# A Relu moved from ScalarE to VectorE as a minimum, and a clamp added behind each int8 rounding

## The chip, the cores and the metric

One NeuronCore of a Trainium2 chip runs the whole program. Its engines are TensorE (PE), VectorE (DVE), ScalarE (ACT), GpSimd (POOL) and SyncE (SP), each with its own queue of instructions in a fixed order; they meet only through semaphores. The metric is the device time of one execution in microseconds (us).

## The reference

A decoder layer with three residual blocks, each closed by a layer norm. x is 4 batches of 512 tokens of 512 channels.

```
x = layernorm(x + linear_attention(x))     # 16 heads, chunks of 64 tokens
x = layernorm(x + int8_expert(x))          # one expert for each batch
x = layernorm(x + lora_experts_ffn(x))     # 8 experts, top 2, F = 1408

# attention: queries and keys after the rotation
q = elu(apply_rope(q)) + 1;  k = elu(apply_rope(k)) + 1

# expert: two linears of this form, silu(gate) * up between them
xs, ws = x / s, w * s                      # s: one factor for each channel
x_scale = max(|xs| over a row) / 127;  w_scale = max(|ws| over a row) / 127
x_q = clip(round(xs / x_scale), -127, 127)
w_q = clip(round(ws / w_scale), -127, 127)
out = x_q @ w_q.T * x_scale * w_scale.T
```

For a value v, elu(v) + 1 is max(v, 0) + exp(min(v, 0)).

## The kernel before, in words

The order on each engine is written out by hand: functions such as `exponential` or `round_rows` are called in the order in which their instructions stand in that engine's queue. A float32 product is made as three matmuls of split operands (hi x hi, lo x hi, hi x lo; lines 218 to 220).

**Attention.** A tile is 128 tokens; a batch has tiles 0 to 3. In `section(b, t)` each engine works on tile t and prepares tile t + 1: PE projects q, k, v and the gate of the next tile (128x512 each) into four PSUM banks called ring. ACT copies q and k to `qk` (line 874), POOL and DVE rotate them, and DVE adds the two halves of the rotation to `rot_a` (`rotated_sum`, line 1263), once for q and once for k. ACT then makes the exponential (`exponential`): a Relu of -rot_a into rot_b (line 901) and an Exp of -rot_b in place (line 903). DVE joins both to `feat` (`features`, line 1270). PE transposes feat, updates the state `s_ps` (line 1821), DVE masks it to `s_bd` (1277), PE makes the numerators `n_ps` (1836), and DVE divides to `att` (1286 to 1304). PE transposes att (1846), ACT takes `att_hi` (919) and DVE `att_lo` (1310), and PE makes the output. On ACT, `gate_out` (893) and `x_hi` (855, to `xT_hi`) stand behind `exponential`; POOL's `split` (718) takes `xT_lo` from xT_hi, which PE needs for the next projection.

**Expert.** The expert of batch b - 1 stands beside the attention of batch b, in the same queues: in tile 0 the channel maxima (`top`, 1361), in tile 1 the scaled tokens and their quantisation, at the end of tile 1 that of the weights, in tile 2 the first linear and its activation, in tile 3 the second linear with both quantisations. The expert of the last batch stands beside the feed-forward part. A quantisation is: `row_scale` (1404 to 1409), `round_rows` on DVE, which multiplies each of four row groups by its inverse scale and adds 1.5 x 2^23, so that the float32 sum is rounded to an integer (line 1416, in place in `scaled_x` or `scaled_w`), then `quantised` on ACT, which subtracts that constant and writes bf16 `qx` or `qw` (941), PE's transposes (1891), ACT's copies to `qxT` and `qwT` (950), and the linear (1913). The first linear has 512 channels (128x2048 values in an operand), the second 256 (128x1024).

**Last section and feed-forward part.** `last_section` is tile 3 of batch 3: no next tile, but the second linear's quantisation of expert 2 and the first preparation of the feed-forward part. Then 44 steps of it follow (4 batches of 11), each with `activation` on DVE (`swish`, `hid`, 1532 and 1538), and the last expert called from `beside(b, f, late)`.

Of the kernel before, what the change touches and what calls it, by code (L numbers as in the profile page):

```python
# [8 lines left out]
ALU = mybir.AluOpType  # L9
ACT = mybir.ActivationFunctionType  # L10
# [9 lines left out]
TT = T // P  # L20
# [9 lines left out]
QMAX = 127.0  # L30
ROUND = 1.5 * 2.0 ** 23
# [133 lines left out]
def slot(b, t, item):  # L165
    k, before = PLACES["a", b, t, item]
    return k, before, before + 1
# [43 lines left out]
def need(engine, semaphore, count):  # L211

    if count > 0:
        engine.wait_ge(semaphore, count)
# [17 lines left out]
def tile_no(b, t):  # L232
    return b * TT + t + 1
# [39 lines left out]
def decoder_layer(nc, a, out):  # L273
# [5 lines left out]
    with ExitStack() as ctx:  # L279
        def sem(name):  # L280
            return ctx.enter_context(nc.semaphore(name))

        def sems(name):
            return [sem(name + "1"), sem(name + "2")]
# [29 lines left out]
        scale = small.take("scale", [P, 2, TT])  # L314
# [66 lines left out]
        rot_a = before.take("rot_a", [P, 2 * D])  # L381
        rot_b = before.take("rot_b", [P, 2 * D])
# [58 lines left out]
        def scaled(e, i, which):  # L441

            if i and which and e == B - 1:
                return w_raw[:, :, D // 2:D]
            return (scaled_x, scaled_w)[i][:, :, 0:CHANNELS[which]]
# [23 lines left out]
        rotated = sem("rotated")  # L469
        neg_ready = sem("neg_ready")  # L470
        exp_ready = sem("exp_ready")
# [24 lines left out]
        w_scaled = sems("w_scaled")  # L496
        scale_ready = sems("scale_ready")
        shifted = sems("shifted")
        q_ready = sems("q_ready")
        silu_ready = sem("silu_ready")  # L500
        act_ready = sem("act_ready")
# [63 lines left out]
        def passed(engine, semaphores, *item):  # L565

            k, before = PLACES[item]
            engine.wait_ge(semaphores[k], before + 1)
# [275 lines left out]
        def _(act):  # L844
# [5 lines left out]
            def x_hi(b, t):  # L850
                need(act, xT_loaded[t % 2], 16 * (b * 2 + t // 2 + 1))
                if not (tile_no(b, t) <= 2):
                    k, _, done = slot(*ahead(b, t, -2), PG)
                    act.wait_ge(filled[k], done)
                act.activation(xT_hi[:, t % 2, :, :], xT_raw[:, t % 2, :, :], ACT.Copy).then_inc(xhi_ready, 1)  # L855
# [37 lines left out]
                act.activation(gate[:, :], ring[k][:, :], ACT.Tanh, scale=0.5).then_inc(drained[k], 1)  # L893

            def exponential(b, t):

                for i in range(2):
                    n = 2 * (tile_no(b, t) - 1) + i + 1
                    act.wait_ge(rotated, n)
                    half = bass.ts(i, D)  # L900
                    act.activation(rot_b[:, half], rot_a[:, half], ACT.Relu, scale=-1.0).then_inc(neg_ready, 1)
                    act.wait_ge(neg_ready, n)
                    act.activation(rot_b[:, half], rot_b[:, half], ACT.Exp, scale=-1.0).then_inc(exp_ready, 1)

            def qT_out(b, t):
                k, _, done = slot(b, t, QT)
# [25 lines left out]
                    act.activation(rows[:, i, 0:C], ring[k][:, 0:C], ACT.Copy).then_inc(drained[k], 1)  # L932

            def quantised(e, which, i):
                act.wait_ge(shifted[which], (2 * e + i + 1) * TT)
                if (e, which) == (B - 1, 1):
                    passed(act, filled, "p", 2, 0, UM0 + 2)
                    passed(act, filled, "p", 2, 0, UM0 + 3)
                for j in range(CHANNELS[which] // P // 2):
                    pair = bass.ts(j, 2 * P)  # L940
                    act.activation(q[i][:, :, pair], scaled(e, i, which)[:, :, pair], ACT.Copy, bias=-ROUND)\
                        .then_inc(q_ready[which], 1)
# [140 lines left out]
            weight_hi(3)  # L1083
            v_out(0, 0)
            exponential(0, 0)
            gate_out(0, 0)
            weight_hi(4)
# [4 lines left out]
            for b in range(B):  # L1092
                for t in range(TT):
                    which, odd_tile = divmod(t, 2)
# [3 lines left out]
                    if expert and t == 2:  # L1098
                        quantised(b - 1, 0, 1)
# [7 lines left out]
                    if expert and odd_tile and more:  # L1107
                        quantised(b - 1, which, 0)
# [9 lines left out]
                    if more:  # L1118
                        exponential(*following(b, t))
                    if expert and t == 3 and more:  # L1120
                        quantised(b - 1, 1, 1)
# [84 lines left out]
            for n in range(N_TILES):  # L1206
                b, f = divmod(n, FT)
# [16 lines left out]
        def _(dve):  # L1224
# [25 lines left out]
            def rotated_sum(b, t, i):  # L1250

                half = bass.ts(i, D)
                n = 2 * (tile_no(b, t) - 1) + i + 1
                need(dve, rot_b_ready, 2 * n)
                if i:
                    k, _, done = slot(b, t, PK)
                    dve.wait_ge(drained[k], done)
                    dve.tensor_tensor(rot_a[:, half].rearrange("p (h i) -> p h i", i=DK),
                                      qk[:, half].rearrange("p (h i) -> p h i", i=DK),
                                      ropes[:, 0, t, :].unsqueeze(1).to_broadcast([P, H, DK]), ALU.mult)\  # L1260
                        .then_inc(rot_a_ready, 1)
                need(dve, rot_a_ready, n)
                dve.tensor_tensor(rot_a[:, half], rot_a[:, half], rot_b[:, half], ALU.add).then_inc(rotated, 1)

            def features(b, t, i):

                half = bass.ts(i, D)
                dve.wait_ge(exp_ready, 2 * (tile_no(b, t) - 1) + i + 1)
                need(dve, s_updated, 2 * (tile_no(b, t) - 1))
                dve.scalar_tensor_tensor(feat[:, half], rot_a[:, half], 0.0, rot_b[:, half], ALU.max, ALU.add)\  # L1270
                    .then_inc(feat_ready, 1)
# [138 lines left out]

            def round_rows(e, which, i):


                out = scaled(e, i, which)
                for t in range(TT):
                    dve.tensor_scalar(out[:, t, :], out[:, t, :], inverse[:, i, t:t + 1], ROUND,
                                      ALU.mult, ALU.add).then_inc(shifted[which], 1)

            def linear_out(e, which, tiles=range(TT)):
                passed(dve, drained, "e", e, which, SW)  # L1420
                for t in tiles:
                    k, _, done = expert_slot(e, which, OX[t])
                    dve.wait_ge(filled[k], done)
                    dve.scalar_tensor_tensor(gu[:, t, :], ring[k][:, :], scale[:, 0, t:t + 1], rows[:, 0, :],
                                             ALU.mult, ALU.mult).then_inc(drained[k], 1)
# [162 lines left out]
            for i in range(2):  # L1588
                rotated_sum(0, 0, i)
# [8 lines left out]
            def section(b, t):  # L1598
# [12 lines left out]
                if expert and t == 3:  # L1611
                    scale_tokens(b - 1, 1)
                    quantise(b - 1, 1, 0)
                attend(b, t)
                rotated_sum(*following(b, t), 0)
                if expert and odd_tile:
                    row_scale(b - 1, which, 1)
# [136 lines left out]
            for n in range(N_TILES):  # L1754
                b, f = divmod(n, FT)
# [493 lines left out]
```

## Time and profile before

| | |
|---|---|
| median of 3 runs | 1119.76 us (1119.3 to 1120.13) |
| the profiled execution | 1119.76 us, span 1118.0 us, mean granted clock 0.954 |
| PE busy | 1002.3 us, 90% |
| DVE busy | 771.6 us, 69% |
| ACT busy | 458.0 us, 41% |
| POOL busy | 471.7 us, 42% |
| chain that ended last | PE 55%, DVE 20%, ACT 8%, POOL 7%, issue 9% |

The span is the time from the first to the last instruction. Times in rows are from the span's start. Busy shares are means over stages with different limits, so that a stage is read from its own stretch of the timeline.

### The profile page before, as it was taken

Reading aid. Unit: us, or ns where it says so; the run is one execution under the profiler, and the core shown is the slowest. Engines: PE = TensorE matmul, PEld = TensorE weight load, DVE = VectorE, ACT = ScalarE, POOL = GpSimd, SP = SyncE. Lnnn points to the kernel's source line nnn. Section 1 sums busy time; section 2 is a strip of 40 time slices with the busy share of each in tenths; the row PEclk is TensorE's granted clock in tenths of the full one; section 3 lists DMA queues with packets and bytes.
Section 4 is the critical chain, followed back from the end, with each engine's and each line's share of the span. In section 5 each row is a group of like instructions: output and inputs, shape, how many; then the busy total and the mean of one; then the engine's idle time right before and its main releaser. Section 6 shows DMA issues by size and latency. Waiting matters only on the chain.

```text
span 1118.0 us, 13400 instructions
## 1 busy us (share of the span) xinstructions
PE 1002.3 (90%) x4880; PEld 804.6 (72%) x4888; DVE 771.6 (69%) x1153; ACT 458.0 (41%) x672; POOL 471.7 (42%) x306
## 2 busy tenths in 40 slices
PE   5899988879887988698998999989979898999995
PEld 3778766667666767576886878878767687788884
DVE  4634986888678878768656667556787546667655
ACT  4423444544454453453514433333254524333331
POOL 3332452435244525446335535344444535434450
PEclk9999999989998998898998999989999898999998
DMA  8100110120013021423222233212212411123201
GB/s 310 48 10 15 53 29 10 48 85 29 10 48 123 20 72 38 167 75 109 71 81 74 71 109 117 101 70 97 102 59 85 146 71 36 72 71 138 77 13 38
DMA packets 41329, 83.73 MB, mean 75 GB/s; under 512 B 2992, under 2 KB 14128, under 8 KB 41264
## 3 DMA queue, kind: packets, MB, share of 16 engines
q1 hardware_dynamic: 32720, 78.14, 20.0%
q10 hardware_dynamic: 8544, 4.73, 1.4%
q8 instruction: 40, 0.66, 0.2%
q14 instruction: 25, 0.20, 0.1%
HBM read 73.42 MB, written 9.44 MB: 74 GB/s over the span
## 4 chain that ended last, share of the span: by engine, by line
PE 55%; DVE 20%; issue 9%; ACT 8%; POOL 7%; DMA 1%; SPq 0%; ACTq 0%; DVEq 0%; POOLq 0%
PE ring L218 7%; PE ring L219 7%; PE ring L220 7%; PE s_ps L218 6%; PE s_ps L219 6%; PE s_ps L220 6%; PE s_ps L1955 5%; PE s_ps L1821 2%; DVE swish L1532 2%; DVE top L1361 2%; POOL hid L773 1%; PE n_ps L218 1%; PE n_ps L219 1%; PE ring L1913 1%; PE n_ps L220 1%
## 5 line engine op out<-in xcount | busy, mean ns | idle before, releaser
L761 POOL TENSOR_TENSOR up_lo<-up_raw,up_hi 128x1280 fp32r<-128x1280 f32 x44 | 131.6, 2991 | 115.0 <-ACT up_hi L991 115.0
L1056 ACT ACTIVATE swish<-s_ps 128x512 f32<-128x512 f32 x88 | 52.1, 592 | 247.5 <-PE s_ps L1955 244.9
L773 POOL TENSOR_TENSOR hid<-hid 128x512 f32<-128x512 f32 x44 | 57.5, 1307 | 216.0 <-DVE hid L1538 216.0
L1532 DVE TENSOR_TENSOR swish<-swish,weightT_even 128x512 f32<-128x512 f32 x44 | 50.9, 1157 | 94.1 <-ACT swish L1056 93.9
L218 PE MATMUL ring<-w_hi,xT_hi 128*128 128x512 f32 x256 | 105.6, 412 | 11.0 <-DVE w_lo L1228 11.0
L1532 DVE TENSOR_TENSOR swish<-swish,weightT_odd 128x512 f32<-128x512 f32 x44 | 50.5, 1148 | 92.1 <-ACT swish L1056 92.1
L219 PE MATMUL ring<-w_hi,xT_lo 128*128 128x512 f32 x256 | 104.8, 410 | 0.0
L220 PE MATMUL ring<-w_lo,xT_hi 128*128 128x512 f32 x256 | 104.5, 408 | 0.0
L766 POOL TENSOR_TENSOR down_lo<-down_raw,down_hi 128x640 fp32r<-128x640 f32 x44 | 82.6, 1877 | 9.8 <-ACT down_hi L1000 9.8
L732 POOL TENSOR_TENSOR rot_b<-qk,ropes 128x256 f32<-128x256 f32 x64 | 58.5, 935 | 48.8 <-ACT qk L874 48.8
L718 POOL TENSOR_TENSOR xT_lo<-xT_raw,xT_hi 128x512 fp32r<-128x512 f32 x16 | 20.9, 1307 | 132.8 <-ACT xT_hi L855 132.8
L218 PE MATMUL s_ps<-fT_hi_even,up_hi 128*128 128x512 f32 x176 | 70.0, 398 | 2.9 <-ACT swish L1056 2.9
L218 PE MATMUL ring<-down_hi,sum_hi 128*128 128x512 f32 x176 | 70.2, 399 | 1.7 <-DVE x_odd L1569 1.7
L219 PE MATMUL s_ps<-fT_hi_even,up_lo 128*128 128x512 f32 x176 | 69.7, 396 | 0.0
L220 PE MATMUL s_ps<-fT_lo_even,up_hi 128*128 128x512 f32 x176 | 69.5, 395 | 0.0
L220 PE MATMUL ring<-down_lo,sum_hi 128*128 128x512 f32 x176 | 68.7, 390 | 0.0
L219 PE MATMUL ring<-down_hi,sum_lo 128*128 128x512 f32 x176 | 68.6, 390 | 0.0
L218 PE MATMUL s_ps<-fT_hi_odd,up_hi 128*128 128x512 f32 x176 | 68.5, 389 | 0.0
L219 PE MATMUL s_ps<-fT_hi_odd,up_lo 128*128 128x512 f32 x176 | 68.5, 389 | 0.0
L220 PE MATMUL s_ps<-fT_lo_odd,up_hi 128*128 128x512 f32 x176 | 68.5, 389 | 0.0
L1538 DVE TENSOR_TENSOR hid<-s_ps,swish 128x512 f32<-128x512 f32 x88 | 60.9, 691 | 8.0 <-PE s_ps L220 4.9
L218 PEld LDWEIGHTS ring<-w_hi,xT_hi 128*128 128x128 f32 x256 | 51.3, 200 | 20.9 <-POOL xT_lo L718 10.3
(275 smaller groups left out, 2645.7 us busy)
## 6 DMA issues: line engine op xcount, KB each, us to landing
up_raw<-in_stream_up SPq DMA_DIRECT2D x44, 640.0 KB, 4.2
down_raw<-in_stream_down SPq DMA_DIRECT2D x44, 320.0 KB, 2.9
x_tok<-in_x SPq DMA_DIRECT2D x4, 1024.0 KB, 5.4
w_raw<-in_w SPq DMA_DIRECT2D x4, 1024.0 KB, 5.1
x_scratch<-scaled_x SPq DMA_DIRECT2D x8, 512.0 KB, 4.0
xT_raw<-in_xT ACTq DMA_DIRECT2D x14, 256.0 KB, 2.6
x_even<-x_scratch SPq DMA_DIRECT2D x3, 1024.0 KB, 7.0
w_raw<-in_wT SPq DMA_DIRECT2D x8, 256.0 KB, 7.9
```

Of the source, the lines that this page charges most:

```text
L218: pe.matmul(out, lhs_hi, rhs_hi, start=start, stop=False)
L219: pe.matmul(out, lhs_lo, rhs_hi, start=False, stop=False)
L220: return pe.matmul(out, lhs_hi, rhs_lo, start=False, stop=stop)
L732: pool.tensor_tensor(b4[:, :, :, two], q4[:, :, :, 1 - two], sin[:, :, two].unsqueeze(1).to_broadcast([P, H, DK // 2]), ALU.mult).then_inc ...
L761: pool.tensor_tensor(up_lo[:, n % 2, :], up_raw[:, n % 2, :], up_hi[:, n % 2, :].bitcast(F32), ALU.subtract).then_inc(up_lo_ready, 1)
L766: pool.tensor_tensor(down_lo[n % 4][:, :], down_raw[:, n % 2, :], down_hi[n % 4][:, :].bitcast(F32), ALU.subtract).then_inc(down_lo_ready, 1)
L773: pool.tensor_tensor(hid[:, 2, :], hid[:, 0, :], hid[:, 1, :], ALU.add).then_inc(sum_ready, 1)
L1056: act.activation(swish[:, choice, :], h_ps[0][:, :], ACT.Silu).then_inc(swish_ready, 1)
L1361: dve.tensor_reduce(top[:, i, 0:C], expert_tokens(e, i, which)[:, :, 0:C].rearrange("p t c -> p c t"), AX.X, ALU.max, apply_absolute_value ...
L1532: dve.tensor_tensor(swish[:, choice, :], swish[:, choice, :], weightT[b % 2][:, choice, :], ALU.mult)\
L1538: dve.tensor_tensor(hid[:, choice, :], h_ps[1][:, :], swish[:, choice, :], ALU.mult)\
L1955: last = pe.matmul(h_ps[i][:, :], l[:, s, cols], r[b % 2][:, 2 + i, :], start=False, stop=True, skip_group_check=True)
```

## The change

In `exponential`, ACT's Relu goes; DVE makes min(rot_a, 0) into rot_b at the end of `rotated_sum`, and ACT's Exp takes it with scale 1 in place of -1. In `round_rows`, one more DVE instruction takes the whole operand in place through a minimum and a maximum, at the rounding constant plus and minus 127; ACT's `quantised` waits for it.

```diff
             def exponential(b, t):
-
                 for i in range(2):
-                    n = 2 * (tile_no(b, t) - 1) + i + 1
-                    act.wait_ge(rotated, n)
+                    act.wait_ge(neg_ready, 2 * (tile_no(b, t) - 1) + i + 1)
                     half = bass.ts(i, D)
-                    act.activation(rot_b[:, half], rot_a[:, half], ACT.Relu, scale=-1.0).then_inc(neg_ready, 1)
-                    act.wait_ge(neg_ready, n)
-                    act.activation(rot_b[:, half], rot_b[:, half], ACT.Exp, scale=-1.0).then_inc(exp_ready, 1)
+                    act.activation(rot_b[:, half], rot_b[:, half], ACT.Exp).then_inc(exp_ready, 1)
...
             def quantised(e, which, i):
-                act.wait_ge(shifted[which], (2 * e + i + 1) * TT)
+                act.wait_ge(clamped[which], 2 * e + i + 1)
...
                 need(dve, rot_a_ready, n)
                 dve.tensor_tensor(rot_a[:, half], rot_a[:, half], rot_b[:, half], ALU.add).then_inc(rotated, 1)
+                need(dve, rotated, n)
+                dve.tensor_scalar(rot_b[:, half], rot_a[:, half], 0.0, None, ALU.min).then_inc(neg_ready, 1)
...
             def round_rows(e, which, i):
 
-
                 out = scaled(e, i, which)
                 for t in range(TT):
                     dve.tensor_scalar(out[:, t, :], out[:, t, :], inverse[:, i, t:t + 1], ROUND,
                                       ALU.mult, ALU.add).then_inc(shifted[which], 1)
+                need(dve, shifted[which], (2 * e + i + 1) * TT)
+                dve.tensor_scalar(out, out, ROUND + QMAX, ROUND - QMAX,
+                                  ALU.min, ALU.max).then_inc(clamped[which], 1)
```

DVE's queue in tile 1 of an expert's batch, before, from the rounding of the tokens (scaled_x) over the attention's division (att) to the rotation sum of q (rot_a) and the row maxima of the weights:

```order
L1416 TENSOR_SCALAR scaled_x<-scaled_x,inverse 128x512 x4
L1286 TENSOR_SCALAR rden<-n_ps 128x16
L1296 SCALAR_TENSOR_TENSOR att<-gate,n_ps 128x256 x2
L1300 RECIPROCAL rden<-rden 128x16
L1304 TENSOR_TENSOR att<-att,rden 128x512
L1263 TENSOR_TENSOR rot_a<-rot_a,rot_b 128x512
L1404 TENSOR_REDUCE row_max<-scaled_w 128x4
```

The same place with the change:

```order
L1414 TENSOR_SCALAR scaled_x<-scaled_x,inverse 128x512 x4
L1417 TENSOR_SCALAR scaled_x<-scaled_x 128x2048
L1285 TENSOR_SCALAR rden<-n_ps 128x16
L1295 SCALAR_TENSOR_TENSOR att<-gate,n_ps 128x256 x2
L1299 RECIPROCAL rden<-rden 128x16
L1303 TENSOR_TENSOR att<-att,rden 128x512
L1260 TENSOR_TENSOR rot_a<-rot_a,rot_b 128x512
L1262 TENSOR_SCALAR rot_b<-rot_a 128x512
L1403 TENSOR_REDUCE row_max<-scaled_w 128x4
```

The clamp (L1417) stands ahead of the attention's division, the minimum (L1262) ahead of the row maxima.

ACT's queue in the same tile, before, from att_hi to the gate:

```order
L919 ACTIVATE att_hi<-ring 128x512
L901 ACTIVATE rot_b<-rot_a 128x512
L903 ACT_TABLE_LOAD
L903 ACTIVATE rot_b<-rot_b 128x512
L901 ACTIVATE rot_b<-rot_a 128x512
L903 ACTIVATE rot_b<-rot_b 128x512
L893 ACTIVATE gate<-ring 128x512
```

and with the change:

```order
L916 ACTIVATE att_hi<-ring 128x512
L900 ACT_TABLE_LOAD
L900 ACTIVATE rot_b<-rot_b 128x512 x2
L894 ACTIVATE gate<-ring 128x512
```

Both Relus are gone; the table load now follows att_hi at once.

DVE's queue in the last section, with the change, from the masks of the adapters to the statistics of the attention's residual (before, the same rows stand without L1417):

```order
L1511 CAST masks<-coef 128x512 x2
L1403 TENSOR_REDUCE row_max<-scaled_x 128x4
L1405 TENSOR_SCALAR scale<-row_max 128x4
L1408 RECIPROCAL inverse<-scale 128x4
L1414 TENSOR_SCALAR scaled_x<-scaled_x,inverse 128x256 x4
L1417 TENSOR_SCALAR scaled_x<-scaled_x 128x4x256
L1316 TENSOR_TENSOR x_tok<-ring,x_tok 128x512
L1318 BN_STATS stats<-x_tok 128x6
```

Here the clamp stands between the four roundings and the residual sum. PE, POOL and SP have the same instructions in the same order as before.

## Rows read from the trace of the kernel before

**Rows 1.** Busy time by engine in two windows: us, PE, PEld, DVE, ACT, POOL, clock, DMA

```profile
38.00:115.00 77.00, 74.62 (x399) 59.41 (x398) 36.40 (x68) 26.78 (x47) 28.02 (x27) 0.98 0.09 27
228.00:341.00 113.00, 96.77 (x521) 74.35 (x522) 92.07 (x142) 53.82 (x79) 45.01 (x34) 0.94 0.13 42
```

**Rows 2.** Groups of ACT's instructions: line, count, busy us, mean ns, idle before

```profile
L901 ACT ACTIVATE rot_b<-rot_a 128x512 f32<-128x512 f32 x32 | 20.1, 628 | 8.6 <-DVE rot_a L1263 8.6
```

**Rows 3.** Groups of DVE's instructions, shapes kept apart

```profile
L1391 DVE TENSOR_TENSOR scaled_x<-x,rows 128x2048 f32<-128x2048 f32 x3 | 6.9, 2289 | 0.7 <-ACT rows L932 0.7
...
L1416 DVE TENSOR_SCALAR scaled_w<-scaled_w,inverse 128x256 f32<-128x256 f32 x12 | 3.4, 347 | 0.0
...
L1242 DVE TENSOR_SCALAR feat<-att_hi,bias_part 128x512 f32<-128x512 f32 x1 | 0.5, 482 | 0.0
L1239 DVE CAST att_hi<-att 128x512 fp32r<-128x512 f32 x1 | 0.4, 421 | 0.0
```

**Rows 4.** Timelines by engine, batch 2, tile 1: start, us, [idle before <-releaser]

```profile
259.16 4.41 DVE L1416 TENSOR_SCALAR scaled_x<-scaled_x,inverse 128x512 f32<-128x512 f32 x4
...
269.83 0.69 DVE L1263 TENSOR_TENSOR rot_a<-rot_a,rot_b 128x512 f32<-128x512 f32 x1
...
278.87 0.71 DVE L1277 TENSOR_TENSOR s_bd<-s_ps,mask 128x528 f32<-128x528 f32 x1 [1.75 <-PE s_ps L1821]
...
261.24 2.04 POOL L732 TENSOR_TENSOR rot_b<-qk,ropes 128x256 f32<-128x256 f32 x2
...
263.61 2.00 ACT L941 ACTIVATE qx<-scaled_x 128x1024 bf16<-128x1024 f32 x2 [4.45 <-DVE scaled_x L1416]
...
271.42 0.63 ACT L903 ACTIVATE rot_b<-rot_b 128x512 f32<-128x512 f32 x1
...
264.72 0.62 PE L1891 MATMUL ring<-ident,qx 128*128 128x128 bf16 x8 [1.11 <-ACT qx L941]
...
274.46 0.50 PE L1792 MATMUL ring<-bias_hl,pick 128*128 128x512 f32 x1 [0.42 <-POOL xT_lo L718]
```

**Rows 5.** Timelines by engine, batch 2, tile 2

```profile
294.55 1.23 DVE L1429 TENSOR_TENSOR act_in<-scaled_w,scaled_x 128x1024 f32<-128x1024 f32 x1 [0.36 <-ACT scaled_w L961]
...
299.55 3.19 DVE L1270 SCALAR_TENSOR_TENSOR feat<-rot_a,rot_b 128x512 f32<-128x512 f32 x2
...
300.47 1.72 POOL L744 TENSOR_TENSOR x_tok<-x_tok,bo_bc 128x512 f32<-128x512 f32 x1
...
302.83 2.10 PE L1821 MATMUL s_ps<-v_ext,feat 64*128 64x132 f32 x8 [1.06 <-issue]
...
310.21 1.17 PE L1821 MATMUL s_ps<-v_ext,feat 64*128 64x132 f32 x8
```

**Rows 6.** Timelines by engine, batch 2, tile 3

```profile
315.94 3.70 DVE L1416 TENSOR_SCALAR scaled_x<-scaled_x,inverse 128x256 f32<-128x256 f32 x4
...
318.59 1.75 POOL L732 TENSOR_TENSOR rot_b<-qk,ropes 128x256 f32<-128x256 f32 x2
...
326.56 0.63 ACT L901 ACTIVATE rot_b<-rot_a 128x512 f32<-128x512 f32 x1 [1.14 <-DVE rot_a L1263]
...
331.00 1.67 PE L1913 MATMUL ring<-qwT,qxT 128*128 128x512 bf16 x7 [1.52 <-ACT qwT L950]
```

**Rows 7.** Timelines by engine, last section

```profile
442.69 1.46 DVE L224 TENSOR_TENSOR part<-stats 128x8 f32<-128x8 f32 x1
...
441.14 2.98 POOL L761 TENSOR_TENSOR up_lo<-up_raw,up_hi 128x1280 fp32r<-128x1280 f32 x1
...
438.98 2.35 DVE L1416 TENSOR_SCALAR scaled_x<-scaled_x,inverse 128x256 f32<-128x256 f32 x4
...
451.89 0.62 PE L1891 MATMUL ring<-ident,qw 128*128 128x128 bf16 x8 [1.10 <-ACT qw L941]
```

**Rows 8.** Timelines by engine, the last expert beside the feed-forward part

```profile
537.09 0.69 DVE L1532 TENSOR_TENSOR swish<-swish,weightT_even 128x512 f32<-128x512 f32 x1 [2.40 <-ACT swish L1056]
...
838.96 1.03 PE L1891 MATMUL ring<-ident,qx 128*128 128x128 bf16 x8 [3.27 <-ACT qx L941]
```

More of the change, by code:

```diff
@@ L498, in decoder_layer @@
         shifted = sems("shifted")
+        clamped = sems("clamped")
         q_ready = sems("q_ready")
```

## The prediction

> **What bounds the kernel now.** I read the windows first, then the groups of instructions of the two edited places, then the timelines of the stretches in which the edited instructions stand. Batch 0 of the attention (38 to 115 us) is PE's alone: 74.6 of 77 us busy, and the rest is not in its steady tiles [rows 1]. With an expert beside the attention (one batch, 228 to 341) PE is busy 96.8 of 113 us and DVE 92.1, nearly as full, while ACT has 53.8: a batch is a relay between DVE, ACT and PE in which DVE is the engine with the least to spare [rows 1]. The granted clock is 0.98 in the first window and 0.94 in the second, so some 13.6 us of that batch ((1 - 0.94) x 113 x 2) run at 1.2 GHz, behind pauses of PE.
>
> **The change, part by part.** Two edits. The first takes the Relu of 128x512 ahead of each Exp from ACT (32 of them, 628 ns) [rows 2] and puts a minimum with zero of the same size on DVE. The second adds, behind each of 16 rounding steps, one clamp on DVE over the whole operand: 8 of 128x2048 and 8 of 128x1024. So ACT loses 20.1 us and DVE gains both.
>
> Price of the new DVE instructions. No immediate minimum of this size is in the trace. The nearest are a cast of 128x512 from SBUF to SBUF, 421 ns, and a multiplication by a scalar per partition, 482 ns; I take 0.45 us. The ceiling is a two-tensor operation (0.69 in the tile rows). The clamp: 347 ns at 256 columns and 482 at 512 give 135 ns for each 256 more, so 2048 columns cost 0.347 + 7 x 0.135 = 1.29 us and 1024 cost 0.75 us. The ceiling for 2048 is the two-tensor multiplication, 2.29 us, and half of that (1.15) for 1024 [rows 3]. I take the low values: the clamp has one tensor operand as the rounding has. DVE then gets 32 x 0.45 + 8 x 1.29 + 8 x 0.75 = 30.7 us more.
>
> A second price is POOL. The four roundings of 128x512 take 4.41 us beside POOL's rotation [rows 4], against 4 x 0.48: each waits for the POOL instruction under way. So a clamp that comes while POOL is in an instruction pays the rest of it. The Trainium skill says so as a rule in Advanced Engine Details and Errata, section VectorE Performance Modes: POOL's instructions and Vector instructions that use both ports block each other. By it the waits below stand and the sum is the one below; without it they fall, which is rival A. The same skill's VectorE: DVE Perf Modes, in its tier table, gives 1227 ns for an fp32 tensor_scalar of 2048 columns, which as an estimate would make the sum 0.2 us smaller.
>
> Batch 0: PE has no idle time in its tiles, and the first minimum stands in DVE's idle stretches. Nothing: 0.
>
> Tile 0 of batches 1 to 3: the first minimum stands where DVE waits for ACT's att_hi, the second where it waits for PE's maxima; ACT's second Exp, two Relus earlier, now waits for the second minimum instead. 0.
>
> Tile 1 (batch 2's stands for all three) [rows 4]: the rounding ends at 263.57, POOL's rotation at 263.28, so the clamp runs alone: 1.29. ACT's qx waits for nothing but DVE (4.45 us) and PE waits 1.11 for qx: all of it is on the path. Queued behind the clamp are att, the sum of the rotation and att_lo. Behind them the second rotation sum, at 269.83, now comes 1.29 + 0.45 later, ends at 272.26, its minimum at 272.7; the second Exp starts there and not at 271.42, although the Relu is gone. Hence xT_lo comes 1.3 later, and PE, which waited 0.42 for it, is 1.3 late. Cost +1.3, three times. The clamp of the weights at 277.1 fits in the 1.75 us of idle time ahead of s_bd. 0.
>
> Tile 2 [rows 5]: ACT is 1.3 us earlier at xT_hi (two Relus), so POOL's x_tok, today at 300.47, starts at 299.2 and is through by 300.5 to 300.9. DVE's two feature instructions, from 299.55, took 3.19 us since they alternated with POOL; now the second has no POOL instruction in its way and ends near 301.8, not 302.74. PE's state update at 302.83 needs it. Gain 0.9, less 0.1 since a minimum of 0.45 stands where DVE idled 0.36: -0.8 in batches 1 and 2. Batch 3 has no such alternation: +0.1.
>
> Tile 3 of batches 1 and 2 [rows 6]: the rounding of x ends at 319.64, POOL's last rotation at 320.34. The clamp waits 0.7 and runs 0.75. Then, on DVE ahead of the second Exp: minimum 0.45, clamp of the weights 0.75, minimum 0.45. That is 3.1 us, less 0.67 of the Relu: Exp and qw behind it are 2.4 late. PE waits for their product (1.52 at the linear), and the end of the batch hangs on it (linear, residual on POOL, statistics). +2.4, twice.
>
> Last section of batch 3 [rows 7]: POOL starts up_lo, 2.98 us, at 441.14, while DVE's fourth rounding ends at 441.33. The clamp comes behind it: 2.8 of waiting (to 444.12) and 0.75. The instruction that pays this wait today is a tiny one (1.46). qx is 3.5 late, and PE has qx ahead of the adapter rows that everything after needs. The second clamp finds POOL idle: 0.75, on the chain to qw, for which PE waits 1.10, and to the first swish. +4.3.
>
> Expert 3 beside the feed-forward part [rows 8]: the clamps of the first linear stand in tiles where DVE then waits 2.40 for ACT: 0. Those of the second: PE already waits 3.27 for qx (+0.75), and the second clamp holds qw and the linear behind it in the same way (+0.7, a little less since PE has other work ahead). +1.4.
>
> Sum: 2 x (1.3 - 0.8 + 2.4) + (1.3 + 0.1 + 4.3) + 1.4 = 12.9 us. The profiled run took 1119.8 (span 1118.0, 1.8 around it), which is the median, so 1132.7.
>
> **The rivals.**
> A, clamps that do not wait for POOL: DVE is back to back and takes its turn first. For it: the four roundings of the last section come in among POOL's. Against it: DVE never got two in a row there. Without the waits (2 x 0.7 + 2.8) the sum is 8.7: 1128.5.
> B, clock: PE pauses 1.3 us more in tile 1 and 3.5 more in the last section. At 302.83, behind a pause, eight small products take 2.10 us, and the next eight, at 310.21, take 1.17 [rows 5]: the pause was followed by a stretch at 1.2 GHz. Two more such stretches of 6.8 us (half of batch 2's 13.6 each) cost 3.4 each where PE is the bound: 1139.5.
> C, the new instructions run at one element per cycle as two-tensor ones: 1.0 more on three large clamps, 0.4 on eight small ones on the path, 0.24 on some ten minima: +8.6, 1141.3.
> D, the other side: the removed Relus set the time. Place: from att_hi to xT_hi in the 11 exponentials beside an expert; price 2 x 0.65 each, 14.3 us, the minima being hidden in DVE's gaps, against 9.9 us of clamps on the path (3 x 1.29 + 8 x 0.75). 1119.8 - 4.4 = 1115.4. It decides if 8 of the 11 give the 1.3 back. Against it: in tile 3 ACT waits 1.14 for DVE's sum before the Relu [rows 6], and DVE is the fuller engine. A milder form, in which PE's slack takes up what tiles 1 and 3 lose, ends at no change.
>
> **How the numbers follow.** The sum as it stands 0.58, A 0.15, B 0.13, C 0.06, D 0.04, its mild form 0.04. The predicted time is the first's, 1132.7. The range goes from below A, 1125.5, where the waits fall and tile 2 gives somewhat more, to B, 1139.5. A measurement of this kernel can tell 0.2%, 2.2 us, from no change. Slower 0.92, same 0.04, faster 0.04.
>
> **What would show it.** Right: DVE about 31 us busier and ACT 20 less; clamp rows of about 1.25 and 0.75 us alone, and one of some 3.5 us in the last section beside up_lo; qx in tile 1 preceded by 5.7 us of waiting and PE's wait for it 2.4; batch 1 to batch 2 some 2.9 us longer; batch 0 as before. Wrong: a clamp above 2 us with POOL idle (C), a longer stretch of low clock in a batch (B), the last section late by less than 2 us (A), or xT_lo of tile 1 no later than today (D).

## The result and the profile after

The changed kernel took 1139.2 us (median of 4 runs, 1138.5 to 1140.4) against 1120.0 us of the kernel before beside it: a ratio of 1.0173, interval 1.0156 to 1.019, so 19.2 us slower. The forecast was 1132.7, in a range of 1125.5 to 1139.5. The sign and the delays came as forecast, the size did not: the sum was 12.9 us where 19.2 were measured, and in the profiled execution (1141.0 us, span 1139.2) 21.2. The measured time lies 0.3 us inside the upper end of the range, which is the time of rival B, the one of the clock.

The page of the changed kernel, and its windows over the same work as [rows 1] (columns as there); batch 2 now begins 6.5 us later:

```profile
span 1139.2 us, 13416 instructions
...
PE 1016.8 (89%) x4880; PEld 817.0 (72%) x4888; DVE 801.2 (70%) x1201; ACT 440.2 (39%) x640; POOL 469.5 (41%) x306
...
38.00:115.00 77.00, 74.62 (x396) 59.53 (x394) 38.86 (x70) 21.62 (x38) 28.01 (x27) 0.96 0.09 28
234.60:350.70 116.10, 101.01 (x525) 77.87 (x526) 98.25 (x153) 49.51 (x71) 44.61 (x34) 0.91 0.13 41
```

DVE is 29.6 us busier (30.7 were reckoned) and ACT 17.8 less. PE does the same work and is 14.5 us busier: its clock in a batch with an expert fell from 0.94 to 0.91, which is the sign that the prediction named for rival B. The sum held no term for it.

The prices, from the groups of DVE (count, then busy us and mean ns), to be laid beside [rows 3]:

```profile
L1262 DVE TENSOR_SCALAR rot_b<-rot_a 128x512 f32<-128x512 f32 x32 | 15.3, 478 | 1.1
...
L1417 DVE TENSOR_SCALAR scaled_x<-scaled_x 128x1024 f32<-128x1024 f32 x4 | 6.4, 1590 | 0.1
L1417 DVE TENSOR_SCALAR scaled_w<-scaled_w 128x2048 f32<-128x2048 f32 x4 | 4.9, 1228 | 0.1
L1417 DVE TENSOR_SCALAR scaled_x<-scaled_x 128x2048 f32<-128x2048 f32 x4 | 4.9, 1227 | 0.1
...
L1417 DVE TENSOR_SCALAR scaled_w<-scaled_w 128x1024 f32<-128x1024 f32 x3 | 2.1, 694 | 0.1
```

A minimum alone takes 0.43 us (its mean, 0.478, holds some that waited), a clamp 1.23 or 0.69: all a little under what was taken, and far from the 2.29 us of the two-tensor operation (rival C). The four clamps of 128x1024 tokens average 1.59, since three of them come while POOL is in an instruction (1.21, 1.21 and 3.25). What PE waits for, kernel before and then changed (us in total, times, longest):

```profile
PE ring L1891 <- ACT qx L941: 10.9, 9, 3.3
```

```profile
PE ring L1892 <- ACT qx L938: 21.3, 9, 4.3
PE ring L1914 <- ACT qwT L947: 3.5, 3, 1.5
PE ring L1892 <- ACT qw L938: 3.4, 2, 1.8
```

Ten more us of waiting for the quantised tokens, and one for the quantised weights (3.4 for 2.4). The changed kernel's timelines (start, us, idle before) show where. Batch 2, tile 1, which answers to [rows 4]:

```profile
270.23 1.23 DVE L1417 TENSOR_SCALAR scaled_x<-scaled_x 128x2048 f32<-128x2048 f32 x1
...
271.49 2.00 ACT L938 ACTIVATE qx<-scaled_x 128x1024 bf16<-128x1024 f32 x2 [5.72 <-DVE scaled_x L1417]
...
272.61 1.98 PE L1892 MATMUL ring<-ident,qx 128*128 128x128 bf16 x16 [2.34 <-ACT qx L938]
...
275.09 0.77 PE L1793 MATMUL ring<-bias_hl,pick 128*128 128x512 f32 x1
...
272.70:276.10 3.40, 3.40 (x23) 2.98 (x23) 3.37 (x4) 3.40 (x5) 0.00 (x0) 0.50 0.02 5
...
279.31 0.63 ACT L900 ACTIVATE rot_b<-rot_b 128x512 f32<-128x512 f32 x1 [1.07 <-DVE rot_b L1262]
```

ACT waits 5.72 (5.7 expected), PE 2.34 (2.4 expected). But then the 16 transpositions and the bias product run at half clock (the window's granted clock is 0.50, that is 1.2 GHz): the bias product takes 0.77 us where it took 0.50 in the kernel before. Tile 2, to [rows 5], and tile 3, to [rows 6]:

```profile
308.11 2.15 DVE L1269 SCALAR_TENSOR_TENSOR feat<-rot_a,rot_b 128x512 f32<-128x512 f32 x2
...
310.36 2.10 PE L1822 MATMUL s_ps<-v_ext,feat 64*128 64x132 f32 x8
...
327.19 1.21 DVE L1417 TENSOR_SCALAR scaled_x<-scaled_x 128x1024 f32<-128x1024 f32 x1
...
336.96 0.63 ACT L900 ACTIVATE rot_b<-rot_b 128x512 f32<-128x512 f32 x1 [3.30 <-DVE rot_b L1262]
...
340.74 1.67 PE L1914 MATMUL ring<-qwT,qxT 128*128 128x512 bf16 x7 [1.52 <-ACT qwT L947]
```

The two feature instructions take 2.15 us where they took 3.19, as expected. In tile 3 the second Exp waits 3.30 for its minimum. The last section, to [rows 7], and expert 3's second linear, to [rows 8]:

```profile
454.11 2.92 POOL L762 TENSOR_TENSOR up_lo<-up_raw,up_hi 128x1280 fp32r<-128x1280 f32 x1
...
454.33 3.25 DVE L1417 TENSOR_SCALAR scaled_x<-scaled_x 128x1024 f32<-128x1024 f32 x1
...
457.61 1.06 ACT L938 ACTIVATE qx<-scaled_x 128x1024 bf16<-128x1024 f32 x1 [8.97 <-DVE scaled_x L1417]
...
458.73 1.03 PE L1892 MATMUL ring<-ident,qx 128*128 128x128 bf16 x8 [4.32 <-ACT qx L938]
...
860.73 1.04 PE L1892 MATMUL ring<-ident,qx 128*128 128x128 bf16 x8 [4.01 <-ACT qx L938]
```

The clamp of 0.69 us takes 3.25 behind POOL's up_lo (3.5 expected). PE, which in the kernel before had work until qx came, stands 4.32 us, and its eight transpositions then take 1.03 us and not 0.62.

**Where the 21.2 us stand.** I read the start of the same DVE instructions in both timelines (the scaling of the tokens, the first output of the linear, the normalisation of a batch, the last write) and took the shift between them. "Again" is a second profiled execution of the same changed kernel, the other columns are the experiments below; all in us against the kernel before's profile.

| place | forecast | after | again | clamps alone | pauses filled | POOL held |
|---|---|---|---|---|---|---|
| batch 0 | 0 | +1.0 | -1.0 | -0.4 | -2.1 | +1.7 |
| tile 0, batch 1 | 0 | +1.2 | +1.1 | 0.0 | +2.0 | +1.1 |
| tile 0, batches 2 and 3 | 0 | +0.2 | -0.1 | +0.7 | -0.2 | +0.2 |
| tile 1, three | +3.9 | +6.4 | +5.7 | +4.7 | +3.8 | +5.6 |
| tile 2, three | -1.5 | -0.9 | -2.5 | -0.3 | -2.4 | -2.6 |
| tile 3, two | +4.8 | +5.1 | +4.4 | +3.9 | +4.5 | +4.5 |
| last section | +4.3 | +6.4 | +6.4 | +4.0 | +4.0 | +1.5 |
| feed-forward part | +1.4 | +1.8 | +1.8 | +0.7 | +1.0 | -0.1 |
| all | +12.9 | +21.2 | +15.8 | +13.3 | +10.5 | +11.9 |

One profile is one execution, and batch 0 shows how far such a sum can be trusted: the instructions there are the same in "after", "again", "pauses filled" and "POOL held", and yet batch 0 ends at 116.5, 114.5, 113.4 and 117.2 us, 3.8 us apart. All of that spread stands already at 54 us; from there to 113 us each shift stays the same. The medians decide the totals, the table only where they come from.

### The profile page after: what moved, and what is told of

It is laid out like the page before. It is cut to its first block, busy times and chain, and to the rows that moved or that the text cites. A ratio compares the mean times of both kernels' runs of the same rounds, so it can differ in the third digit from the quotient of the medians.

```text
span 1139.2 us, 13416 instructions
## 1 busy us (share of the span) xinstructions
PE 1016.8 (89%) x4880; PEld 817.0 (72%) x4888; DVE 801.2 (70%) x1201; ACT 440.2 (39%) x640; POOL 469.5 (41%) x306
## 4 chain that ended last, share of the span: by engine, by line
PE 59%; DVE 24%; ACT 6%; issue 5%; POOL 4%; DMA 1%; SPq 0%; DVEq 0%; ACTq 0%; POOLq 0%
PE ring L218 8%; PE ring L219 7%; PE ring L220 7%; PE s_ps L218 6%; PE s_ps L219 6%; PE s_ps L220 6%; PE s_ps L1956 5%; PE s_ps L1822 2%; DVE scaled_x L1414 2%; DVE swish L1533 2%; PE ring L1914 2%; DVE top L1360 2%; POOL hid L774 2%; DVE row_max L1403 1%; PE n_ps L218 1%
## 5 line engine op out<-in xcount | busy, mean ns | idle before, releaser
L218 PE MATMUL ring<-w_hi,xT_hi 128*128 128x512 f32 x256 | 107.9, 422 | 11.8 <-DVE w_lo L1225 11.8
```

What stands on the lines that cost most here:

```text
L218: pe.matmul(out, lhs_hi, rhs_hi, start=start, stop=False)
```

## The experiments

My theory: the edits cost what the sum says, and PE's longer pauses add lower clock behind them. The rivals: the minimum costs by itself; the waits are all there is; what I took for the clock was one execution's chance. Every ratio is against the kernel before on the same chip; differences between variants on different chips are taken from the ratios.

**The two edits apart.** First only the minimum, with ACT again waiting for the rounding:

```
-                act.wait_ge(clamped[which], 2 * e + i + 1)
+                act.wait_ge(shifted[which], (2 * e + i + 1) * TT)
...
-                need(dve, shifted[which], (2 * e + i + 1) * TT)
-                dve.tensor_scalar(out, out, ROUND + QMAX, ROUND - QMAX,
-                                  ALU.min, ALU.max).then_inc(clamped[which], 1)
```

> Only the first edit: the Relu is gone from ScalarE and the minimum stands on VectorE; nothing is clamped. Theory T (each of the two edits costs where it lies on the DVE to ACT to PE relay, and PE's longer pauses add stretches of lower clock): from the anchors of the changed kernel, the places that only the minimum can have moved are the start (+1.0) and the tile 0s (+1.15, +0.1, +0.1); tile 2 gave back 1.0 twice and tile 1 and tile 3 should give a few tenths back, since one Relu of 0.63 goes and one minimum of 0.43 comes. So about 0: 1119 to 1121. Rival M (the minimum, a third instruction in each DVE chain to the Exp, is what costs): 8 to 10 of the 19 us, 1128 to 1130. Rival R (the Relu was the limit of tile 2 in every batch, and the clamp hid it): 1115 to 1117.

Measured 1118.0 against 1119.0 (12 and 23 runs), ratio 0.9989, interval 0.9972 to 1.0005: no difference that can be told. Rival M falls. Then only the clamps, the kernel before with these edits:

```
-                act.wait_ge(shifted[which], (2 * e + i + 1) * TT)
+                act.wait_ge(clamped[which], 2 * e + i + 1)
...
+                need(dve, shifted[which], (2 * e + i + 1) * TT)
+                dve.tensor_scalar(out, out, ROUND + QMAX, ROUND - QMAX,
+                                  ALU.min, ALU.max).then_inc(clamped[which], 1)
```

> Only the second edit: the clamp behind each rounding; Relu and Exp stay on ScalarE as before. Theory T: nearly the whole loss, +17 to +20 (1137 to 1140), as the clamps hold the transpositions of qx and, in tile 3 and the last section, stand in front of the second Exp. Rival M: +9 to +11 (1129 to 1131), the other half being the minimum's. Rival I (the two edits make each other worse, since DVE is full only with both): each alone costs under 6 us.

Measured 1133.0, ratio 1.013 (1.0112 to 1.0147): +14.1 us, not the 17 to 20 that I wrote. So the clamps carry the loss, and rivals M and I fall, but -1 and +14 do not make 19: some 6 us are left.

**The clamps apart**, those of the first linear and (with `which == 1`) those of the second, each on the kernel with the clamps alone:

```
-                act.wait_ge(clamped[which], 2 * e + i + 1)
+                if which == 0:
+                    act.wait_ge(clamped[which], 2 * e + i + 1)
+                else:
+                    act.wait_ge(shifted[which], (2 * e + i + 1) * TT)
...
+                if which == 0:
+                    need(dve, shifted[which], (2 * e + i + 1) * TT)
+                    dve.tensor_scalar(out, out, ROUND + QMAX, ROUND - QMAX,
+                                      ALU.min, ALU.max).then_inc(clamped[which], 1)
```

> Clamps of the first linear alone (8 of 128x2048), Relu and Exp on ScalarE as before. Theory T (from the clamps-only profile, whose DVE anchors moved by +1.3, +2.0 and +1.7 in the three tile 1s, -0.6, -0.6 and +0.9 in the tile 2s, and by 0 to +0.7 in the feed-forward part): +4.5 to +5.5, 1123.5 to 1124.5. The forecast's terms for the same places, 3 x 1.3 and 0, give +3.9. Rival S (a clamp costs by its length, 1.23 against 0.69 us): the first linear has two thirds of the 14 us, +9.

> Clamps of the second linear alone (8 of 128x1024). Theory T: tile 3 +2.0 and +2.2, last section +4.0, feed-forward part +0.2 after a part is given back, so +8 to +9, 1127 to 1128; with the first linear's run this adds up to the +14 of both. Rival S: a third of the 14, +5. Rival P (the clock answers to the sum of pauses in a batch, so that the two do not add up): both together differ from 14 by over 3.

Measured 1123.0 (1.003; 1.0011 to 1.005) and 1130.3 (1.0095; 1.0073 to 1.0117): 3.4 and 10.6 us by the ratios, together 14.0, where both have 14.5 by theirs, so rival P falls too. The first is a little less than I wrote and the second more (1130.3 for 1127 to 1128). Rival S had it the other way round: the short clamps cost three times what the long ones do, so that their place counts here and not their length. In the first run's profile tile 1 grew by 1.26, 1.21 and 1.22, which is the forecast's 1.3. In the second's the last section grew by 6.55 with no minimum anywhere: the surplus of the last section does not need the minimum.

**PE kept busy in its pauses.** Products that nobody reads, in the changed kernel, written to the bank that the transpositions of qx fill next:

```
+            def fill(n, e, which):
+                k, free, _ = expert_slot(e, which, XT0)
+                need(pe, drained[k], free)
+                for _ in range(n):
+                    pe.matmul(ring[k][:, :].rearrange("p (c m) -> p c m", m=P), ident16[:, :],
+                              ident16[:, :].unsqueeze(1).to_broadcast([P, 4, P]), start=True, stop=True)
...
+                if expert and t == 1:
+                    fill(9, b - 1, 0)
                 if expert and odd_tile:
                     transposed(b - 1, which, 0)
...
                 up_base(0, 0)
+                fill(18, b - 1, 1)
                 transposed(b - 1, 1, 0)
```

> The changed kernel with products on TensorE that nobody reads, in the pauses in which it waits for qx: 9 of 128 x 512 bf16 (about 0.21 us each, 1.9 us) in each tile 1, whose pause is 2.0 to 2.4 us, and 18 (3.8 us) in the last section, whose pause is 4.3 us. They end before qx is there. Theory T: part of the loss is the lower clock behind the longer pause (stretches of 3.4 us at 1.2 GHz begin at 156.6, 272.7 and 388.8, where the kernel before has none); with PE kept busy they go, 1.7 us each where PE is the bound, and some of the last section's: 1132 to 1136 against 1139.2. Rival W (the loss is waiting alone, the clock is a bystander): 1139 to 1140. Rival L (the products delay the transposition a little each): 1140 to 1142.

Measured 1130.0, ratio 1.0097 (1.0081 to 1.0112): 8.5 us off the changed kernel's 1.0173 by work that computes nothing. That is more than theory T had (1132 to 1136), and rivals W and L fall. Its timeline in batch 2's tile 1, and the window of the 9 us that begin 20 us after the scaling of the tokens in the last section:

```profile
266.01 2.12 PE L2073 MATMUL ring<-ident 128*128 128x512 bf16 x9
...
268.54 0.62 PE L1892 MATMUL ring<-ident,qx 128*128 128x128 bf16 x8 [0.41 <-ACT qx L938]
...
270.31 0.48 PE L1793 MATMUL ring<-bias_hl,pick 128*128 128x512 f32 x1
...
451.30:460.30 9.00, 8.30 (x62) 7.20 (x62) 7.12 (x23) 6.47 (x10) 0.00 (x0) 1.00 0.19 71
```

The same 9 us in the changed kernel and with the clamps alone, where the pause was 2.86 us and not 4.32:

```profile
458.80:467.80 9.00, 9.00 (x54) 8.14 (x55) 4.82 (x17) 6.03 (x9) 0.00 (x0) 0.72 0.01 2
```

```profile
454.36 0.62 PE L1895 MATMUL ring<-ident,qx 128*128 128x128 bf16 x8 [2.86 <-ACT qx L942]
...
454.40:463.40 9.00, 8.29 (x62) 7.17 (x62) 7.12 (x23) 6.49 (x11) 0.00 (x0) 1.00 0.20 73
```

In the changed kernel the clock stands at 0.72 over these 9 us and PE gets through 54 instructions, in the other two at 1.00 and through 62. With PE filled, tile 1 costs 1.31, 1.22 and 1.23, the last section 4.0: the forecast's 1.3 and 4.3. The Trainium skill states in TensorE: Matmul & The Clock Gate, What's actually happening, that the throttled state is the default and activity releases it; these rows agree, with 1.00 where PE had been kept busy and 0.72 where it had stood 4.32 us. A pause of 2.86 us, with the clamps alone, left the clock at 1.00 too.

The pause was 4.32 us and not 2.86 because of the clock ahead of it: over the same 7 us before PE comes to wait, the granted clock was 0.76 in the changed kernel (446.4 to 453.4) and 0.51 with the clamps alone (442.0 to 449.0), so that PE was through its work 1.5 us sooner. With the second linear's clamps alone it was 0.76 too, and the pause 4.24.

The control, 4 such products in the shorter pause (1.1 us) of tile 1 in the kernel before:

```
+                if expert and t == 1:
+                    fill(4, b - 1, 0)
                 if expert and odd_tile:
                     transposed(b - 1, which, 0)
```

> The control: the kernel before with 4 such products (0.85 us) in the pause of 1.1 us ahead of qx in each tile 1, nothing in the last section. Theory T: the pause of 1.1 us was followed by no stretch of lower clock there, so there is nothing to give back: 1119 to 1121. Rival C (any pause costs clock, the clock looks at the pauses of the whole tile together): the later stretches of a batch go too, 1115 to 1118.

Measured 1118.3, ratio 0.9987 (0.9974 to 1.0): no change, as the theory has it. So idle products as such gain nothing where the clock stays up behind the pause (1.00 behind each of these three with and without them).

**The wait for POOL.** One line in the changed kernel, between POOL's adapter rows and its second up_lo:

```
             adapter_rows(0)
+            pool.wait_ge(clamped[1], 2 * (B - 2) + 1)
             up_low(1)
```

> The changed kernel with one wait more: in the last section POOL starts its second up_lo (2.92 us) only when the clamp of the tokens is through; up_lo is not needed before tile 1 of the feed-forward part. Theory T (the clamp of 3.25 us is 0.70 of work and 2.55 of waiting for the POOL instruction under way): the clamp takes 0.7, qx comes 2.5 earlier, and PE's pause of 4.3 before qx falls to about 1.8, so a stretch of low clock may go too: 2.5 to 5 us less than the changed kernel, ratio to before 1.013 to 1.015. Rival N (the clamp is slow there for its own reasons, or the transpositions are hidden behind what PE waits for later): no change, 1.017.

```profile
451.84 0.69 DVE L1418 TENSOR_SCALAR scaled_x<-scaled_x 128x1024 f32<-128x1024 f32 x1
...
452.61 2.91 POOL L762 TENSOR_TENSOR up_lo<-up_raw,up_hi 128x1280 fp32r<-128x1280 f32 x1 [0.96 <-DVE scaled_x L1418]
...
453.68 0.62 PE L1893 MATMUL ring<-ident,qx 128*128 128x128 bf16 x8 [1.81 <-ACT qx L939]
```

The clamp takes 0.69, the pause 1.81, and the median is 1132.2, ratio 1.0116 (1.0101 to 1.0132): 6.4 us by the ratios for 2.56 us of waiting. Rival N falls. The last section's growth falls from 6.4 to 1.5, which is the 2.56 and 2.4 of clock. That is more than the 2.5 to 5 I wrote; the remaining 1.5 us I can't place.

**The changed kernel again**, on the same chip as three variants, with nothing edited:

> The changed kernel once more, as a second look at it beside the variants. Theory T (both edits together cost 5 to 6 us more than the two apart, 14 and -1, because the longer pause of PE in tile 1 and the last section sets off a stretch of low clock that lands where PE is the bound): ratio 1.016 to 1.019 again, and in the profile the last section again near 36 us from the scaling of the tokens to the first swish product (35.9 then, 33.5 with the clamps alone) and tile 1 again with a stretch at half clock behind qx. Rival X (that surplus was one execution's chance): 1.012 to 1.014, the last section near 33.5.

Measured 1137.6 against 1118.3, ratio 1.0172 (1.0152 to 1.0192). The surplus repeats, rival X falls, and the place repeats too: last section +6.4, 4.37 us of pause, clock 0.72 behind it; +1.5 at the start of the feed-forward part. Tile 1 of batch 2, +1.9 in the first profile, was +1.2 in this one.

**Both cures**, POOL held as above and PE filled:

```
+            pool.wait_ge(clamped[1], 2 * (B - 2) + 1)
             up_low(1)
...
+                if expert and t == 1:
+                    fill(9, b - 1, 0)
...
+                fill(7, b - 1, 1)
                 transposed(b - 1, 1, 0)
```

> The changed kernel, both edits whole, with POOL's second up_lo held until the clamp of the tokens in the last section and with 9 idle products in PE's pause of each tile 1 and 7 in that of the last section, now 1.8 us. Theory T (the two causes, the wait for POOL and the clock behind the pauses, are apart): the 6.5 us of the POOL wait and the 4 to 6 us of the tile 1s add, 1126 to 1128, ratio 1.006 to 1.008. Rival J (they are one cause, the pause of the last section): 1130 to 1132, as each alone.

Measured 1128.2, ratio 1.0088 (1.0067 to 1.0109): half of the loss is gone with both edits whole. The two cures add only in part (8.5 and 6.4 us apart, 9.4 together by the ratios), and the expected 1.006 to 1.008 was missed by a little. Each cure takes the same 2.4 us of clock in the last section, which I had not allowed for; the other 3.1 us of the overlap are not placed.

**Is there something in it for the kernel before?** It has pauses of 3 to 5 us that have nothing to do with this change. First, products in nine of them (`fill` now takes the bank itself; two of the places):

```
             def maxima(e, which):
+                if (e, which) == (B - 1, 0):
+                    k, free, _ = expert_slot(e, which, MX)
+                    need(pe, drained[k], free)
+                    fill(17, ring[k][:, :])
...
                 k, before = aux_slot(b, MT)
+                if b:
+                    pe.wait_ge(drained[k], before)
+                    fill(20 if b == 1 else 14, ring[k][:, :])
```

> The kernel before with products that nobody reads in its long pauses, sized to end before what PE waits for: 17 ahead of the numerators of tile 0 in batches 2 and 3 (pause 4.0 us), 16 ahead of the output product of the last section (3.8), 17 ahead of the maxima of expert 3 (4.0), 13 and 14 ahead of its second linear's channel rows and qx (3.2, 3.3), 20, 14 and 14 ahead of the three transpositions of the masks (4.6, 3.3, 3.3). Theory T (each of these pauses is followed by a stretch of 3.4 to 6.8 us at half clock, and PE is the bound behind it): 1.5 to 3 us each where PE is the bound, 8 to 15 in all: 1104 to 1111. Rival C (DVE and ACT set the time behind these pauses, the clock is a bystander there): 1116 to 1120. Rival L (the products end late and hold up the real ones): above 1120.

Measured 1121.5, ratio 1.0017 (1.0004 to 1.0029): the mean clock rose from 0.954 to 0.975, and the time, for which I had written 1104 to 1111, did not fall. The maxima of expert 3 show one reason:

```profile
469.59 5.53 PE L1786 MATMUL ring<-ident 128*128 128x512 bf16 x17 [4.04 <-DVE scaled_x L1424]
```

The pause was a wait for the bank, not for the maxima, so the products came behind it and took PE 5.5 us more. In the last section they kept the clock up, and PE then stood 2.36 us for qx, for which it had not waited before. But ahead of the numerators of tile 0, 0.8 and 0.9 us went each time. So only those, and expert 3's second linear and the last masks:

```
             def numerators(b, t):
+                if b > 1 and t == 0:
+                    need(pe, gated, 2 * (tile_no(b, t) - 1))
+                    need(pe, den_ready, tile_no(b, t) - 1)
+                    fill(17, n_ps[:, 0, :])
                 need(pe, s_masked, 2 * tile_no(b, t))
...
+                if (e, which, i) == (B - 1, 1, 0):
+                    k, free, _ = expert_slot(e, which, XT0)
+                    need(pe, drained[k], free)
+                    fill(14, ring[k][:, :])
```

> A try at beating both: the minimum alone (ratio 0.999), with idle products only where the earlier run of many showed a gain or no loss: 17 ahead of the numerators of tile 0 in batches 2 and 3 (0.8 and 0.9 us gained each), 13 and 14 ahead of the channel rows and qx of expert 3's second linear (1.0 together), 14 ahead of the masks of the last preparation (up to 2). Theory T: 0.999 less 2.7 to 4.7 us, 0.995 to 0.997. Rival C (a stretch of low clock that goes at one place comes back at the next pause): 0.998 to 1.000.

> The same idle products in the kernel before. Theory T: 2.7 to 4.7 us less than before, 0.996 to 0.998. Rival C: 0.999 to 1.001.

Measured 1115.1 (0.9967; 0.9954 to 0.998) and 1114.4 (0.9968; 0.9952 to 0.9985): each 0.3% faster than the kernel before, and so faster than both kernels. Rival C had at least 0.998 and 0.999 for them; the first interval just touches that, the second ends below it. Kernel before and filled, ahead of the numerators of batch 3:

```profile
345.66 2.03 PE L1836 MATMUL n_ps<-s_bd,q_T 128*64 128x132 f32 x16 [3.98 <-DVE s_bd L1277]
```

```profile
340.68 3.84 PE L1786 MATMUL n_ps<-ident 128*128 128x512 bf16 x17
...
344.88 1.12 PE L1845 MATMUL n_ps<-s_bd,q_T 128*64 128x132 f32 x16 [0.36 <-DVE s_bd L1277]
```

The 16 products behind the pause take 1.12 us where they took 2.03.

## Why the prediction fell short

- **Batch 0, taken as nothing.** Nothing speaks against it: no difference beyond the 3.8 us by which executions of the same instructions differ there.
- **Tile 0, taken as nothing: wrong in batch 1, by 1.1 us.** The seven profiles with the minimum have +1.0 to +2.0 there, five of the six without it 0.0 (the control with 4 idle products had +0.7). The step that failed is that the minimum stands in DVE's idle time. It came while POOL was rotating, and pushed a tiny product under POOL's next instruction:

```profile
129.62 0.97 DVE L1262 TENSOR_SCALAR rot_b<-rot_a 128x512 f32<-128x512 f32 x1
...
134.72 1.28 POOL L719 TENSOR_TENSOR xT_lo<-xT_raw,xT_hi 128x512 fp32r<-128x512 f32 x1 [4.42 <-ACT xT_hi L856]
134.75 1.27 DVE L1375 TENSOR_TENSOR tiny<-amax,tiny 128x4 f32<-128x4 f32 x1
```

  A product of four columns takes 1.27 us there; in the kernel before it came 0.1 us ahead of xT_lo and took 0.17. The root and the channel rows hang on it.
- **Tile 1, +1.3 each: the mechanism right, the term too small.** The clamp costs 1.2 to 1.3 in each of the twelve tiles behind whose pause the granted clock stands at 1.00 for 4 us (three each of the first linear's clamps alone, pauses filled and both cures, and one each of "again", clamps alone and POOL held), and 1.7 to 2.4 in each of the nine where it is 0.57 to 0.65 (all three of the changed kernel, two each of the other three). I had put the stretch at half clock behind the longer pause under rival B at 0.13; it was not a rival to the sum but a further term of it. B's 1139.5 hit the time in part by luck: it had two stretches at 3.4 us each, where I find 1.9 to 2.6 in the three tile 1s and 2.4 in the last section, and the rest came from places that it did not name.
- **Tile 2, -0.8 twice: right in the changed kernel's profile; +0.1 for batch 3: wrong by 1.0.** It has -1.0 and -1.0, but "again", pauses filled and POOL held each have -2.5 or -2.6 in one of the two. Batch 3 has +1.1 where +0.1 was written. The clock goes with it: at the end of that tile the granted clock is 0.56 over 11 us (426.9 to 437.9), against 0.69 in the kernel before (415.0 to 426.0), and with both cures, where it is 0.69 again, the tile has -0.2.
- **Tile 3, +2.4 each: right,** +2.9 and +2.2, again +2.2 and +2.2. PE's pause grew here too, from 1.65 to 2.9 us, and the clock behind it fell to 0.57 in both batches with the clamps alone. Yet the tile cost the same 2.0 us there as with the second linear's clamps alone, where it was 0.62 and 1.00: here the lower clock behind the pause cost nothing that can be told.
- **Last section, +4.3: the delay right, the term too small by 2.1.** The clamp waits for POOL as forecast, which puts rival A out: 3.25 us, and 0.69 when POOL is held. The Trainium skill's rule in Advanced Engine Details and Errata, VectorE Performance Modes, by which the forecast let the clamp wait, agrees with both numbers. But the pause that the delay opens, 4.32 us, costs 2.4 us of clock besides, in both executions; without that it is 4.0.
- **Feed-forward part, +1.4:** the clamps of the first linear cost nothing, as written. Those of the second gave +0.75 and +1.6, and 2.1 us were given back at two later places: 1.2 behind a pause of 2.9 us for swish (granted clock 0.66 over 886 to 896 in the kernel before, 0.83 in the changed one) and 0.9 at the one of 3.3 us for the masks (0.66 over 934 to 944, 0.83 in the changed one). Another +1.5 came at the start: the same 103 products took 24.4 us at a granted clock of 0.93 (508.4 to 532.8), and 22.9 at 1.00 in the kernel before (488.9 to 511.8) and with the clamps alone. The second linear's clamps alone and both cures have these 1.5 us too, pauses filled and POOL held do not, so the pauses of the last section alone do not explain it.
- **Prices:** 0.43, 1.23 and 0.69 for 0.45, 1.29 and 0.75. Rival C falls, and D with it: without the Relus nothing was won that can be told (ratio 0.9989).

So the failed step is chiefly one: I reckoned PE's added pauses at their length. In the changed kernel they cost their length and, in tile 1 and the last section, a stretch at 1.2 GHz behind them. By the table that is 1.9 to 2.6 us in the three tile 1s (5.7 and 6.4 against 3.8 filled) and 2.4 in the last section, 4.3 to 5.0 together. With the 1.1 of tile 0 and the 1.5 at the start of the feed-forward part, less the 1.1 by which the second linear's clamps stayed under their term, that is 5.8 to 6.5 us, and the distance between 12.9 and 19.2 is 6.3. The match is better than the profiles can carry, as theirs are 8.3 and 2.9.

Two things stay open. Filling gave 8.5 us by the ratios, and 3.5 to 4.2 of them lie outside these places, in stretches that differ from one execution to the next. And I can't say what decides which of two like pauses brings the clock down: with the clamps alone PE stood 2.37 us in batch 1's tile 1 and its products behind kept 0.39 us, in the changed kernel it stood 2.01 and they did not. It isn't the pause alone: with the first linear's clamps alone PE stood 2.37, 2.38 and 2.37 us in the three tile 1s and the clock stayed at 1.00 behind all three, while with both linears' clamps and the same 2.37 us it was 1.00, 0.62 and 0.61. Batch 2 of either, first linear's clamps and then both:

```profile
265.47 0.62 PE L1899 MATMUL ring<-ident,qx 128*128 128x128 bf16 x8 [2.38 <-ACT qx L945]
```

```profile
268.52 1.98 PE L1895 MATMUL ring<-ident,qx 128*128 128x128 bf16 x16 [2.37 <-ACT qx L942]
```

## What to carry to other kernels

Where an engine relay feeds the matrix engine, price a delay twice: its length, and the lower clock behind the pause that it opens. Where the matrix engine is the bound behind the pause, the second price belongs in the sum with a range of its own, from nothing to what rows at both clocks give, since a pause of the same length did not always bring the clock down here. Ask of a new DVE instruction which POOL instruction is under way when it comes, and of the small ones behind it too; holding a POOL instruction that nobody needs yet can be worth more than its wait. Idle products in a pause paid here only where three things held: they ended before the pause did, they did not stand behind the very wait that made the pause (as they did for the bank), and the matrix engine was the bound behind it.

## What the runs showed that I had not expected

Work that nobody reads made a kernel 8.5 us (0.75%) faster, and 0.3% faster even where nothing had been added. A mean clock of 0.975 instead of 0.954 bought nothing when the products stood in the wrong pauses. One and the same stretch of instructions, batch 0, ended at 113.4 to 117.2 us in different executions, so that a profile alone can't carry a difference of 3 us. And two edits that cost -1 and +14 us by themselves cost 19 together. The profiles place 2.4 us of that surplus behind one pause of the last section that was 1.5 us longer; as the second linear's clamps alone show the same pause and the same growth, that is where the stretches of low clock happened to lie, and not a proven effect of having both edits. The rest of the surplus is open.
